# Reordering the first stage of an attention and expert-routing kernel: norms ahead, routing in pieces, splits read from PSUM

## The chip, the cores and the metric

One core of one Trainium2 chip. The metric is the device time of one execution in microseconds. Before the change it is 520.81 us, the median of 3 runs (520.51 to 521.76). The traces come from one profiled execution, which took 519.13 us; its span, from the first to the last instruction, is 517.4 us.

## The reference

The input x is 8 batches of 512 tokens with 128 channels. The reference computes `xn = layernorm(x)` and returns `x + attention(xn) + experts(xn)`.

- Attention: q, k and v are projections of xn with biases; 16 heads of 8 channels; `scores = q k^T * attn_scale`; a mask by chunks of 64 tokens hides later positions; softmax; weighted sum of v; an output projection.
- Experts: `logits = xn @ Wr` (8 experts), softmax, the two largest probabilities, scaled to sum 1. For each expert in turn the tokens that chose it are ranked by a running count over all 4096 tokens; the first 320 are kept, the others overflow, and a token that has overflowed is not eligible for later experts. Kept tokens go through `gelu(x W1 + b1) W2 + b2` of the expert with their weight; overflowing ones get the fallback `gelu(x fw1 + fb1) fw2 + fb2` in place of their sum.

All arithmetic is float32 in the reference.

## The kernel before

The engines are PE (matmul), DVE (elementwise), ACT (activations), POOL (elementwise and indirect DMA) and SP (DMA issue). Each runs its own instruction list in order; semaphores tie them. There are three stages, each a block of its own, and no engine starts a stage before all have ended the one ahead. All order is written out by hand.

**First stage (L257 to L659), by batches of four tiles of 128 tokens.** DVE takes statistics of x in four chunks of two batches (`statistics`), POOL raises the variance to the power -0.5 (`reciprocal_root`), DVE normalises into `xn_s` (`layer_norm`, L412) and POOL copies it to `xn_all` (`keep`). PE transposes (L621) into the one bank `pt`, ACT copies to `xnT`. PE projects q and k (L632) into two banks `pq` and the routing logits (L635) into `pl`. DVE adds bias and scale into `qs` (L439, L442). Each of q and k is then split into three bf16 parts: ACT rounds `qs` to part 0 (L563), DVE subtracts it into `rem` (L450), ACT rounds that to part 1 (L569), DVE subtracts again to part 2 (L456). SP stores the parts to `qp_d` and `kp_d` (L306) and `xnT` to `xnT_d` (L299). On odd batches the fallback of that batch runs too: `fb_first` (L603, four chunks), gelu on ACT (L554), `fb_second` (L613, four tiles) on PE, and a bias add on DVE (L464). The batches 1 to 6 run in a loop of two. After it SP issues 32 loads of `mq` and `mk` (`load_m`, 64 KB each) for the batches 0 and 1 and two of `xT2`, and DVE does the routing of all tokens: softmax, the two maxima with masks, and the shares (L501 to L524).

**Second stage (L739 to L1221).** For each batch PE computes scores of two bf16 parts for 20 slots (`products`, L1091, and `masks`, L1100) into three pairs of banks. 14 slots are copied by ACT (L1038) and halved by DVE, 6 are reduced by DVE (L841). They give the row maxima, used as shifts. In the first four batches the fallback of the even batches runs between slots, in the last four the experts. In batch 0 DVE also ranks the tokens: for each expert `eligible` (L963, L965), two small matmuls on PE (`rank`, L1192), and `overflow` (L955 to L960), then the slots (L973 to L993). POOL waits for them and scatters the rows of `xn_all` to `xg_d` with 64 indirect DMAs (L807), two for each tile. SP's order is: the expert weights 0 and 1; for the batches 2 and 3 `load_m`, when two batches before is done, and xT2; `load_qk` of the third stage for the batches 0 and 1; `load_m` of 4 and 5; two xT2; a wait for all scatters; then the rows of the experts (L755).

**Third stage (L1288 to L1588).** Attention proper on three parts, POOL gathers the expert rows, and the result is stored.

## Time and profile before

| | |
|---|---|
| median of 3 runs | 520.81 us (520.51 to 521.76) |
| the profiled execution | 519.13 us |
| its span | 517.4 us |
| PE busy | 424.2 us (82%) |
| DVE busy | 377.1 us (73%) |
| ACT busy | 345.4 us (67%) |
| POOL busy | 241.5 us (47%) |
| DMA queue of SP | 56.08 MB, 44.4% of 16 engines |
| mean granted TensorE clock | 0.915 |

A busy share is a mean over the whole span. Where an engine stood idle, the profile names the instruction that released it. The timeline's rows carry the start, the time, the engine, the line and the tiles; SPq is SP's issue of a DMA, not its transfer. PE records of float32 count two passes for each matmul.

### The profile page before, as it was taken

The numbers are of one execution on the slowest core, as the hardware profiler recorded it, in microseconds if no ns is written. First come the engines' busy times: TensorE is split into PE (matmuls) and PEld (weight loads), VectorE is DVE, ScalarE is ACT, GpSimd is POOL, SyncE is SP. The second block draws the span as 40 slices with busy tenths as digits, with TensorE's granted clock in tenths as the row PEclk, the third lists the DMA queues.
The fourth block names the chain that finished last, engine by engine and source line by source line (L and its number), as shares of the span: only waits on it lengthen the run. The fifth ranks groups of instructions, "written<-read, shape, count | busy, mean of one in ns | idle before, by whom it ended". The sixth has DMA issues, their size and how long they took to land. (4 is left out here: it accounts for less than half of the span.)

```text
span 517.4 us, 10491 instructions
## 1 busy us (share of the span) xinstructions
PE 424.2 (82%) x3350; PEld 222.5 (43%) x3350; DVE 377.1 (73%) x809; ACT 345.4 (67%) x411; POOL 241.5 (47%) x243
## 2 busy tenths in 40 slices
PE   1799991489887941888999957999999999999994
PEld 0456661235525420544655533344444444344442
DVE  4988866488978760788887883867667767776774
ACT  2367860278767640657788747888878887888780
POOL 7631120017777778783000007754727563655670
PEclk9999996569979785888999987999999999999997
DMA  7555566804258885024363101083757374747001
GB/s 192 211 192 195 195 234 176 168 1 135 72 145 146 145 148 120 2 67 127 94 147 111 45 15 30 18 178 69 163 110 165 67 150 95 156 106 136 22 2 42
DMA packets 45599, 59.40 MB, mean 115 GB/s; under 512 B 9514, under 2 KB 37628, under 8 KB 44396
## 3 DMA queue, kind: packets, MB, share of 16 engines
q1 hardware_dynamic: 40316, 56.08, 44.4%
q0 software_dynamic: 4096, 2.62, 2.5%
q10 hardware_dynamic: 1152, 0.26, 0.3%
q8 instruction: 19, 0.31, 0.3%
q14 instruction: 16, 0.13, 0.1%
HBM read 44.00 MB, written 20.71 MB: 125 GB/s over the span
## 5 line engine op out<-in xcount | busy, mean ns | idle before, releaser
L1382 ACT ACTIVATE pb<-ps 128x1024 f32<-128x1024 f32 x160 | 155.3, 1025 | 30.4 <-PE ps L1504 30.4
L1038 ACT ACTIVATE cp<-pm 128x1024 bf16<-128x1024 f32 x112 | 111.1, 1022 | 64.1 <-PE pm L1100 55.6
L1417 DVE TENSOR_TENSOR pb<-pb,keep_min 128x512 f32<-128x512 f32 (+1 forms) x160 | 106.5, 677 | 57.3 <-ACT pb L1382 56.9
L1504 PE MATMUL ps<-qT,kT 74*128 74x384 bf16 (+3 forms) x512 | 95.1, 305 | 4.3 <-ACTq L1372 1.9
L807 POOL DMA_INDIRECT xg_d<-xn_all,idx x64 | 65.6, 1025 | 65.1 <-DVEq L995 45.9
L841 DVE TENSOR_REDUCE blkmax<-pm 128x8 f32<-128x1024 f32 x48 | 58.5, 1220 | 42.8 <-PE pm L1100 42.4
L1522 PE MATMUL po<-pb,v_s 128*32 128x512 f32 (+3 forms) x1024 | 88.5, 441 | 1.0 <-DVE pb L1417 0.7
L1348 POOL DMA_INDIRECT g<-y_d,idx_s x64 | 70.9, 1107 | 23.9 <-issue 17.1
L1091 PE MATMUL pm<-mk,mq 32*128 32x128 bf16 (+3 forms) x512 | 44.8, 323 | 34.0 <-PEq L257 16.1
L1504 PEld LDWEIGHTS ps<-qT,kT 74*128 74x128 bf16 x512 | 37.7, 98 | 76.0 <-ACT pb L1382 47.0
L1100 PE MATMUL pm<-hide,ident_bf 128*128 128x256 bf16 (+1 forms) x320 | 50.0, 271 | 0.0
L850 DVE TENSOR_TENSOR half<-cp 128x512 bf16<-128x512 bf16 x112 | 46.3, 454 | 0.0
L1091 PEld LDWEIGHTS pm<-mk,mq 32*128 32x128 bf16 x512 | 12.7, 93 | 71.3 <-issue 36.3
L1356 POOL TENSOR_TENSOR g<-g,wgt 128x512 f32<-128x512 f32 x16 | 18.3, 1144 | 47.9 <-DMA g<-y_d,idx_s 46.5
L1325 POOL MEMSET v_s<- 128x1760 f32 x1 | 1.6, 1565 | 73.1 <-POOLq L739 73.1
L1522 PEld LDWEIGHTS po<-pb,v_s 128*32 128x32 f32 x1024 | 22.4, 109 | 28.7 <-issue 21.6
L1100 PEld LDWEIGHTS pm<-hide,ident_bf 128*128 128x128 bf16 x320 | 21.2, 101 | 26.4 <-issue 25.9
L1174 PE MATMUL ph<-xgT,w_s 128*128 128x320 f32 x64 | 25.5, 506 | 7.1 <-DVE y_s L936 4.0
L1184 PE MATMUL ph<-w_s,hT 128*128 128x128 f32 (+1 forms) x192 | 26.9, 278 | 0.0
L1141 PE MATMUL ph<-xT,fw_s 128*128 128x512 f32 x32 | 21.7, 771 | 3.2 <-DVE yfb_all L942 3.2
L1184 PEld LDWEIGHTS ph<-w_s,hT 128*128 128x128 f32 (+1 forms) x192 | 23.0, 173 | 1.1
L1043 ACT ACTIVATE hT<-ph,bT 128x320 f32<-128x320 f32 x32 | 16.6, 530 | 9.3 <-PE ph L1174 9.2
(145 smaller groups left out, 585.6 us busy)
## 6 DMA issues: line engine op xcount, KB each, us to landing
qT<-qp_d SPq DMA_DIRECT2D x24, 384.0 KB
kT<-kp_d SPq DMA_DIRECT2D x24, 384.0 KB
mq<-qp_d SPq DMA_DIRECT2D x64, 64.0 KB
mk<-kp_d SPq DMA_DIRECT2D x64, 64.0 KB
w_s<-in_L_ffn_W_dram SPq DMA_DIRECT2D x16, 256.0 KB, 3.1
qp_d<-parts SPq DMA_DIRECT2D x8, 384.0 KB, 2.6
kp_d<-parts SPq DMA_DIRECT2D x8, 384.0 KB, 3.1
xT<-xnT_d SPq DMA_DIRECT2D x12, 256.0 KB, 3.7
```

What stands on the lines that cost most here:

```text
L807: pool.indirect_dma_start(out=xg_d[:, :], out_offset=bass.IndirectOffsetOnAxis(ap=idx[:, a, t:t + 1], axis=0), in_=xn_all[:, t, :], in_off ...
L841: dve.tensor_reduce(blkmax[:, n % 2, s * 8:s * 8 + 8], pm[:, bank:bank + 2, :].rearrange("p a (b c) -> p (a b) c", c=P), AX.X, ALU.max).th ...
L850: dve.tensor_tensor(half[:, y // HY, y % HY, :, :], cp[:, (n * NY + y) % NCP, :, 0:P // 2], cp[:, (n * NY + y) % NCP, :, P // 2:], ALU.max ...
L1038: act.activation(cp[:, y % NCP, :, :], pm[:, bank:bank + 2, :].rearrange("p a (b c) -> p (a b) c", c=P), ACT.Copy).then_inc(b_cp, 1)
L1091: pe.matmul(pm[:, bank + b, at * P:(at + m) * P], mq[rows, n % 2, hg, qt * P:(qt + 1) * P], mk[rows, n % 2, hg, kt * P:(kt + m) * P], star ...
L1100: mm = pe.matmul(d, ident_bf[:, :], hide[:, :].unsqueeze(1).to_broadcast([P, 1 if s < 8 else 2, P]), start=False, stop=True, skip_group_ch ...
L1184: mm = pe.matmul(py[0:n, 0, s * P:(s + 1) * P], hT[:, j, c, s0:s0 + n], w2_s[:, j, c, :], start=(c == 0), stop=(c == FC - 1))
L1348: pool.indirect_dma_start(out=g1[:, slot, a, j, :], out_offset=None, in_=y_d[:, :], in_offset=bass.IndirectOffsetOnAxis(ap=idx_s[:, slot, ...
L1382: act.activation(pb[:, r, :], ps[:, s:s + 2, :].rearrange("p a c -> p (a c)"), ACT.Exp).then_inc(a_e, 1)
L1417: dve.tensor_tensor(v, v, m, ALU.min).then_inc(a_m, 1)
L1504: mm = pe.matmul(o, kT[0:SROWS, k % 2, h, kt * P:(kt + 1) * P], qT[0:SROWS, k % 2, h, 0:nq], start=(c0 % 512 == 0), stop=True, skip_group_ ...
L1522: mm = pe.matmul(po[W * a:W * (a + 1), r, 0:nq], v_s[:, k % 2, v0:v0 + W], pb[:, ring((k, g, u)), c0:c0 + nq], start=(kt == 3 and half == ...
```

## The change

The first stage is written anew; the second loses the ranking, and the third is the same. What it does:

- The chunks of x are batch 0, batch 1, and then three pairs. `fw1` and `fw2` are loaded after the third chunk, the broadcast rows last.
- DVE and POOL normalise two tiles of each batch each, straight into `xn_all`; `xn_s` and the copy on POOL go. `xnT` holds all batches, so its stores don't gate later batches.
- The scale goes into the q weights and the q bias once (`scale_q`), so the projections come out scaled. ACT adds the bias while it rounds part 0 straight from PSUM, DVE makes the remainder straight from PSUM; `qs` goes. `pq` has three banks.
- The transposes and the logits of all batches are done by the time batch 3 is split. All logits stay in one bank, and the routing reads them from there.
- The routing is cut in pieces between the four operations of each split: shift of the logits in batch 3, probabilities, maxima and shares in batch 4, the ranks of four experts in each of batches 5 and 6, the slots in batch 7. The rank matmuls stand between fallback pieces on PE.
- The fallback of batches 0 to 3 is done here, in 32 pieces spread over PE's list; batches 4 to 7 follow in the second stage.
- SP issues `load_m` of slot 0 behind the stores of batch 3, of slot 1 behind those of batch 4, and xT2 behind those of batch 5.
- POOL fills the ones rows of `kT` at the end of its list.

```diff
-                for k in range(2):
-                    sp.wait_ge(s_st[k], 64 + 1)
-                    load_m(sp, k)
-                for k in range(2):
-                    sp.wait_ge(s_st[k], 64 * (B // 2) + 1)
-                    sp.wait_ge(s_xst[k], 16 * (B // 2) + 1)
-                for j in range(2):
-                    sp.dma_start(xT2[:, j, :], xnT_d[:, 2 * j * T:(2 * j + 1) * T]).then_inc(s_xl[j], 16)
+                for n in range(2):
+                    store_xnT(n)
+                for n in range(B):
+                    for m in (2 * n + 2, 2 * n + 3):
+                        if m < B:
+                            store_xnT(m)
+                    store_parts(n)
+                    if n in (3, 4):
+                        sp.wait_ge(s_st[n - 3], 64)
+                        load_m(sp, n - 3)
+                    if n == 5:
+                        sp.wait_ge(s_xst, 16 * B)
+                        for j in range(2):
+                            sp.dma_start(xT2[:, j, :], xnT_d[:, (B // 2 + j) * T:(B // 2 + j + 1) * T]).then_inc(s_xl[j], 16)
...
+                def normalise(n):
+
+                    dve.wait_ge(s_rs, CHUNK_OF[n] + 1)
+                    for t in range(n * TPB, n * TPB + HALF):
+                        dve.tensor_scalar(xn_all[:, t, :], x_all[:, t, :], mv[:, t:t + 1, 0], rstd[:, t:t + 1],
+                                          ALU.subtract, ALU.mult).then_inc(s_xn, 1)
+
+                def rest_of(n, m):
+
+                    col = BQC if m == 0 else BKC
+                    dve.wait_ge(s_p1, 2 * n + m + 1)
+                    dve.wait_ge(s_qk, 2 * n + m + 1)
+                    if n:
+                        dve.wait_ge(s_p3, 2 * (n - 1) + m + 1)
+                    dve.scalar_tensor_tensor(out=rem[:, m, :], in0=pq[:, pa_bank(n, m), :], scalar=bT[:, col:col + 1],
+                                             in1=parts[:, n % 2, m, 0, :], op0=ALU.add, op1=ALU.subtract).then_inc(s_r1, 1)
...
+                def ranks(e):
+                    if e > 0:
+                        overflow(e - 1)
+                    if e < E:
+                        eligible(e)
+
+                def split(n, at, end):
+                    rest_of(n, 0)
+                    at[0]()
+                    rest_of(n, 1)
+                    at[1]()
+                    last_part(n, 0)
+                    at[2]()
+                    last_part(n, 1)
+                    at[3]()
+                    end()
...
+                statistics(0)
+                statistics(1)
+                normalise(0)
+                scale_q()
+                statistics(2)
+                normalise(1)
+                dve.wait_ge(s_bcr, 16 * 4)
+                split(0, (nothing, lambda: normalise(2), lambda: normalise(3), nothing), lambda: statistics(3))
+                split(1, (nothing, lambda: normalise(4), lambda: normalise(5), nothing), lambda: statistics(4))
+                split(2, (nothing, lambda: normalise(6), lambda: normalise(7), nothing), nothing)
+                split(3, (nothing, nothing, nothing, shift_logits), lambda: fallback_out(0))
+                split(4, (probabilities, lambda: largest(0), lambda: largest(1), shares), nothing)
+                split(5, tuple(lambda e=e: ranks(e) for e in range(0, 4)), lambda: fallback_out(1))
+                split(6, tuple(lambda e=e: ranks(e) for e in range(4, 8)), lambda: fallback_out(2))
+                split(7, (lambda: ranks(E), chosen_slots, kept_slots, skip_others), nothing)
+                fallback_out(3)
...
+                def first_parts(n):
+
+                    if n >= 2:
+                        act.wait_ge(s_st[n % 2], 64 * (n // 2))
+                    for m, col in ((0, BQC), (1, BKC)):
+                        act.wait_ge(s_qk, 2 * n + m + 1)
+                        act.activation(parts[:, n % 2, m, 0, :], pq[:, pa_bank(n, m), :], ACT.Identity,
+                                       bias=bT[:, col:col + 1]).then_inc(s_p1, 1)
...
+                second_parts(2)
+                copy_xnT(6)
+                copy_xnT(7)
+                first_parts(3)
+                second_parts(3)
+                gelus(1, (0, 1))
+                first_parts(4)
                 act.wait_ge(s_z, 1)
                 act.activation(pr[:, :, :], tmp[:, :, :], ACT.Exp).then_inc(s_e, 1)
+                second_parts(4)
+                gelus(1, (2, 3))
+                first_parts(5)
+                second_parts(5)
+                gelus(2, (0, 1))
+                first_parts(6)
+                gelus(2, (2, 3))
+                second_parts(6)
+                first_parts(7)
+                gelus(3, (0,))
+                second_parts(7)
+                gelus(3, (1, 2, 3))
...
+                transpose_xn(0)
                 pe.wait_ge(s_wl, 16)
                 pe.wait_ge(s_wtc, 2)
+                pe.wait_ge(s_sq, 2)
+                transpose_xn(1)
+                for m in range(2):
+                    project(0, m)
+                route_logits(0)
+                route_logits(1)
+                project(1, 0)
                 pe.wait_ge(b_w, 32)
+                transpose_xn(2)
+                piece(0)
+                transpose_xn(3)
+                piece(1)
+                project(1, 1)
...
+                def step(n, pieces, ranks):
+                    project(n + 1, 0)
+                    piece(pieces[0])
+                    project(n + 1, 1)
+                    for at, i in enumerate(pieces[1:]):
+                        if at < len(ranks):
+                            rank(ranks[at])
+                        piece(i)
+
+                step(3, (6, 7, 8, 9, 10), ())
+                step(4, (11, 12, 13, 14, 15), ())
+                pe.wait_ge(s_const, 5)
+                step(5, (16, 17, 18, 19), (0, 1, 2))
+                rank(3)
+                step(6, (20, 21, 22, 23), (4, 5, 6))
+                rank(7)
+                for i in range(24, 4 * (FC + TPB)):
+                    piece(i)
```

## Rows read from the trace of the kernel before

**Rows 1.** Windows, the seam: stretch, length, busy time of each engine, PEclk, DMA share, GB/s.

```profile
79.30:95.20 15.90, 0.00 (x0) 0.00 (x0) 7.83 (x22) 0.00 (x0) 0.00 (x0) 0.57 0.75 144
```

**Rows 2.** Timeline at the seam (start, us, engine, line, operation), and a page row.

```profile
77.65 0.88 SPq L243 DMA_DIRECT2D mq<-qp_d  x1
...
87.47 0.18 DVE L524 TENSOR_TENSOR rsm<-rsm 128x32 f32<-128x32 f32 x1
...
93.86 0.83 SPq L315 DMA_DIRECT2D xT<-xnT_d  x2
...
95.29 0.62 PE L1091 MATMUL pm<-mk,mq 32*128 32x512 bf16 x4 [16.06 <-PEq L257]
...
kp_d<-parts SPq DMA_DIRECT2D x8, 384.0 KB, 3.1
```

**Rows 3.** Timeline, PE's groups of the first stage.

```profile
15.56 3.75 PE L632 MATMUL pq<-xnT,wT 128*128 128x512 f32 x4 [0.89 <-ACT xnT L547]
...
33.34 1.88 PE L632 MATMUL pq<-xnT,wT 128*128 128x512 f32 x4
...
35.06 0.95 PE L635 MATMUL pl<-wr_s,xnT 128*128 128x8 f32 x8
...
37.73 0.60 PE L621 MATMUL pt<-ident,xn_s 128*128 128x128 f32 x4
...
70.46 3.87 PE L603 MATMUL ph<-xnT,fw_s 128*128 128x512 f32 x8
...
75.39 3.84 PE L613 MATMUL py<-fw_s,hfb 128*128 128x128 f32 x32 [1.06 <-ACT hfb L554]
```

**Rows 4.** Groups by form, 0 to 130 us: busy, mean ns, idle before.

```profile
L456 DVE TENSOR_TENSOR parts<-rem,parts 128x512 bf16<-128x512 f32 x16 | 10.4, 690 | 7.3 <-ACT parts L569 7.3
L554 ACT ACTIVATE hfb<-ph,bT 128x512 f32<-128x512 f32 x16 | 10.2, 689 | 0.3 <-PE ph L603 0.2
...
L412 DVE TENSOR_SCALAR xn_s<-x_all,mv,rstd 128x128 f32 x24 | 6.6, 339 | 0.0
...
L439 DVE TENSOR_SCALAR qs<-pq,bT,scale_s 128x512 f32<-128x512 f32 x8 | 6.4, 805 | 0.2
...
L554 ACT ACT_TABLE_LOAD x3 | 3.8, 1283 | 0.1
```

**Rows 5.** Timeline, DVE's routing: its first steps, two rank steps, the slots.

```profile
79.87 0.41 DVE L506 TENSOR_REDUCE rsm<-route 128x32 f32<-128x256 f32 x1
...
101.49 0.19 DVE L955 SCALAR_TENSOR_TENSOR ovf<-ph,elig 128x32 f32<-128x32 f32 x1 [0.33 <-PE ph L1193]
...
102.74 0.19 DVE L955 SCALAR_TENSOR_TENSOR ovf<-ph,elig 128x32 f32<-128x32 f32 x1 [0.33 <-PE ph L1193]
...
110.95 0.18 DVE L973 TENSOR_SCALAR rsm<-rsm 128x32 f32<-128x32 f32 x1
...
113.55 0.27 DVE L993 CAST idx<-rsm 128x32 int32<-128x32 f32 x2
```

**Rows 6.** Timeline, SP's first loads for batch 2 and batch 3.

```profile
120.64 0.33 SPq L243 DMA_DIRECT2D mq<-qp_d  x1
...
141.18 0.31 SPq L243 DMA_DIRECT2D mq<-qp_d  x1
```

**Rows 7.** The scatters by tile, then timeline and windows before the first expert.

```profile
L807 POOL DMA_INDIRECT xg_d<-xn_all,idx x64: 970/972/1833, 114.8 to 198.6; - x64
...
195.69 0.90 SPq L780 DMA_DIRECT2D xT<-xnT_d  x2
...
197.08 0.61 PE L1091 MATMUL pm<-mk,mq 32*128 32x512 bf16 x4 [10.10 <-DMA mk<-kp_d]
...
206.34 0.98 PE L1161 MATMUL ph<-ident,route 128*128 128x128 f32 x3 [8.12 <-DMA route<-xg_d]
...
198.00:202.00 4.00, 0.23 (x3) 0.00 (x0) 0.00 (x0) 1.02 (x1) 3.43 (x4) 0.50 0.66 129
202.00:206.00 4.00, 0.00 (x0) 0.00 (x0) 0.00 (x0) 0.00 (x0) 3.20 (x4) 0.50 0.18 47
```

More of the change, by code:

```diff
@@ new lines, in store_parts @@
+                def store_parts(n):
+                    sp.wait_ge(s_p3, 2 * n + 2)
+                    sp.wait_ge(s_p2, 2 * n + 2)
+                    sp.wait_ge(s_p1, 2 * n + 2)
+                    for d, blocks, m, first, part, some in ((qp_d, QBLOCKS, 0, 0, 1, 1), (qp_d, QBLOCKS, 0, 1, 0, NPARTS),
+                                                            (kp_d, NPARTS, 1, 0, 0, NPARTS), (qp_d, QBLOCKS, 0, 4, 0, 2)):
+                        sp.dma_start(d[(n * blocks + first) * P:(n * blocks + first + some) * P, :].rearrange("(j p) t -> p j t", p=P),
+                                     parts[:, n % 2, m, part:part + some, :]).then_inc(s_st[n % 2], 16)
@@ L572, in _ @@
-                copy_xnT(0, 0)
-                batch(0, 0)
-                act.wait_ge(s_xgz, 32)
-                with act.Fori(0, B // 2 - 1) as i:
-                    for k in (1, 2):
-                        batch(i, k)
-                batch(B // 2 - 1, 1, last=True)
+                copy_xnT(0)
+                copy_xnT(1)
+                act.wait_ge(s_sq, 2)
+                first_parts(0)
+                second_parts(0)
+                copy_xnT(2)
+                copy_xnT(3)
+                first_parts(1)
@@ L618, in transpose_xn, with piece @@
-                def transpose_xn(n, k):
-                    pe.wait_ge(s_xn, n + 1)
+                    for c in range(FC):
+                        mm = pe.matmul(py[:, 0, t * P:(t + 1) * P], hfb[:, c, t * P:(t + 1) * P],
+                                       fw2_s[:, c, :], start=(c == 0), stop=(c == FC - 1))
+                    if t == TPB - 1:
+                        mm.then_inc(s_y, 1)
+                def piece(i):
+                    f, j = divmod(i, FC + TPB)
+                    if j < FC:
+                        fb_first(f, j)
+                    else:
+                        fb_second(f, j - FC)
@@ L1046, in _ @@
                 for n in range(B // 2):
-                    slots = FB1 if n else FB1_0
+                    slots = FB1
                     for t in range(NS):
```

503 lines of the change are left out of this document (214 added, 289 removed).

## Prediction

> **What bounds the kernel now.** The page's engine shares are a mean over three stages with different limits, so I read the stages first, by windows, and then the timeline at their seams. Three places can change with this edit.
>
> First, the seam after the first stage. From 79.3 to 95.2 us PE does nothing at all and its granted clock falls to 0.57 [rows 1]. The timeline names the two reasons [rows 2]: SP issues the 32 loads of mq and mk one after another from 77.65 on, reaches the two xT2 loads at 93.86, and PE's first product of the second stage starts at 95.29; beside it DVE does routing until 87.65. So SP's queue sets the end, and behind it DVE is late next, 7 us earlier.
>
> Second, batch 0 of the second stage. SP's first load of batch 2 waits for the 20 slots of batch 0, and that of batch 3 for those of batch 1: 120.64 and 141.18 [rows 6]. Batch 0 took 25.3 us (120.64 - 95.29), batch 1 20.5. The difference is the eight rank round trips on DVE and PE, and PE at its lower level after the gap.
>
> Third, the first expert. The 64 scatters start at 114.8 and the last at 198.6 [rows 7], 1.33 us apart; PE then stood idle 8.1 us until the gathered rows landed at 206.3. In 202 to 206 the DMA engines are 0.18 busy: it is the scatters, not the transfers, that end this wait. Ahead of it PE waited 10.1 us for mk of batch 4 (197.08), with the DMA queue full; that wait I expect to stay.
>
> Inside the first stage PE is nearly full: 16 projections, 8 logits, 8 transposes and 16+16 fallback pieces of 0.94, 0.95, 0.60, 0.97 and 0.96 us [rows 3] are 58.3 us as durations (neighbours overlap by about 0.16, so some 53 start to start), between 15.56 and 79.23. At the beginning two projections take 3.75 us, later 1.88: the early ones ran at the lower level (1.2 against 2.4 GHz).
>
> **The change part by part.** All on the profile's scale (span 517.4, execution 519.13).
>
> *SP's 32 loads moved* into the stores of batches 3 and 4: 16.2 us leave the seam (77.65 to 93.86). In their new place each 16 take 8.1 us. Those of slot 0 follow the stores of batch 3 (about 44.5 to 52.6), and the stores of batch 4 are ready only at about 58: free. Those of slot 1 (60.6 to 68.7) hold back the stores of batch 5, ready at 65.6, by 3 us; on these waits ACT's first part of batch 7, needed by DVE at about 75. They land near 74, so it fits with 1.5 us to spare. Without the loads and the routing the stage can't end before its PE work and the last stores: about 80.5.
>
> *Splits from PSUM, half the norms on POOL.* DVE loses 16 qs operations of about 0.8 (12.4 us) [rows 4] and half the norms (16 of 32 at 0.34, 5.4); the remainder now reads PSUM, so I price it as the qs operation, 0.8, not as the 0.69 of the SBUF operation (bounds 0.69 and 0.9). ACT's first part reads PSUM; its price lies between 0.6 and 0.7, next to the gelu of the same shape, 0.69. POOL's tensor_scalar is in no row; even at twice DVE's 0.34 two of them take 1.4 us for a batch, beside DVE's norms of the batch and ahead of their use, and I set it at nothing; the far bound is that DVE's norms wait for them, 1.4 for each of batches 2 to 7, 8 us, of which only what PE then waits for counts (in E). The loop's table loads of 1.28, two for each of its three passes, go; I count 3 (gelu, exp, gelu) in their place. Nothing of ACT is late in the first half.
> The Trainium skill (ScalarE: Activation LUTs, What ACT_TABLE_LOAD costs) adds a drain of about 1.38 us to each switch. By that rule the tail below would be up to 2.8 us longer, two switches being on it; here the idle time before the 16 gelus is 0.3 us in all, three loads included [rows 4], which leaves no room for a drain, so I go by the row.
>
> *Start.* x comes in smaller first pieces, but PE's order puts the transposes of batch 1 ahead of the first projection, and DVE does the statistics of batches 2 and 3 before that norm. I get 15.0 for the first projection against 15.56 now (bounds 12.5 and 17: DVE's first remainder also waits for the broadcast rows, which now are issued last).
>
> *Front, to all logits in PSUM.* 8 projections, 8 logits, 6 transposes and 6 pieces are about 21.5 us start to start; some 2.5 us more because the first 5 us run at the lower level, and about 2 us of waits for norms and copies of xnT (pt is one bank, ACT has second parts in front of its copies): 15.0 + 26 = 41. Bounds 38 and 44.
>
> *Tail, from 41.* The routing now sits in DVE's queue between splits, and it goes through ACT: exp stands behind two gelus that wait for PE's pieces 8 and 9, behind two first parts, and needs a table. 41.1 + two projections and pieces to about 47.1, first parts 1.3, table 1.28 and exp 0.4 (as a 256-column step of DVE, 0.41): 50.0. DVE from there: routing 79.87 to 87.66 in the old place is 7.8 [rows 5], with one remainder 0.8 and two last parts 1.4: 60.0. Split of batch 5: 3.0, four rank steps (1.25 apart with 0.33 of waiting before; the first is half a step) 3.7, fallback 0.7: 67.4. Split of batch 6: 3.0 + 4.4 + 0.7: 75.5. Split of batch 7 to its last part: remainders 1.6, last rank 0.6, slots 1.9 (110.95 to 113.82 is 2.9 with the piece that comes after), last parts 1.4, waits 0.5: 81.5. Its four stores: issue at SP's pace of 0.48 (16.2 us for 34) 1.9, landing 3.1, seam 0.6 (93.86 + 0.83 to 95.29) [rows 2]: 87. Meanwhile PE waits for ACT at the second gelus of fallback 1, about 5 us, then for the rank steps; its last pieces end near 84, so PE is close behind. Result: the second stage starts at 87 instead of 95.3, 8.3 us earlier. Bounds: 80.5 as above, and 92 if PE's stop near 50 puts it to the lower level (the five us of pieces behind it cost double) on the way to the ranks. I take 87, the sum itself.
>
> *Second stage, batch 0* without ranks: at best as batch 1, 20.5, a gain of 4.8; at worst PE restarts at its lower level after a shorter idle, 2. I take 4.
>
> *Scatters earlier.* They start with the stage and take 84.8 us: they end, in today's clock of the second stage after batch 0, at 120.6 - 20.5 + 84.8 = 185 instead of 199.6. SP then issues the rows right behind the xT2 loads (195.69, two of 0.45), at 196.6, not 203.7. The rows can't land before what is queued; the DMA engines were still 0.66 busy in 198 to 202 and nearly idle after [rows 7], so about 201.5 against 206.3. Bounds: 2 (queue drains late) and 7 (scatter traffic gone makes mk of batch 4 land earlier too); I take 5. The Trainium skill (DMA: Bandwidth & Descriptors, Queues, rings and completion order) says that descriptors of one row are consumed in ring order; by that the rows land behind batch 5's loads, the cap I use, and by landing alone (about 3 us after issue) the gain would be 6.7.
>
> *Third stage*: unchanged, and it starts only when all of the second has ended; it moves as a block.
>
> Sum: 8.3 + 4 + 5 = 17.3. 519.13 - 17.3 = 501.8 for one execution; the median before is 1.7 above the profiled one, so 503.5.
>
> **The rivals.**
> A, the tail doesn't chain: DVE finds its inputs ready, PE is the bound and the stage ends at 80.5 to 83. For it: PE is the full engine now; against: exp behind ACT's gelus and eight round trips in DVE's order. 14 + 4 + 5 = 23: 498. Chance 0.27.
> B, the rows' gain is lost: the scatters end early but the DMA queue, busy to 201 us, holds the rows and mk as long as before. 8.3 + 4 + 0.5: 508. Chance 0.12.
> C, the tail is worse: PE drops to the lower level around its wait at 50 and reaches the rank steps late, DVE waits for it in each. The seam moves to about 93: 2.3 + 4 + 5 = 11.3: 509.5. Chance 0.10.
> D, the other side: PE never rises for long in the new first stage, because waits for ACT and DVE are spread over it. The price is one us for each us of work at the lower level. The second stage must start later than 95.3 + 9 = 104.3 for a loss, 17 us of PE's 53 at half rate on top of the forecast. With 25 us so: 87 + 25 = 112, 520.8 + 16.7 - 9: 528.5. For it: two projections at 3.75; PE's level fell in the gap. Against: in the existing loop, whose groups also wait for ACT and DVE, they take 1.88 at 33 us. Chance 0.04.
> E, the loads as moved break the order: DVE's norms wait for POOL's and slot 1's loads hold batch 5's stores beyond the slack, the 8 us at the seam are lost, and the gain is only that of batch 0 and the rows, 9: 512. Chance 0.04.
>
> The forecast itself has 0.43. Faster by over 0.3% (1.6 us, what a measurement here can tell from none) 0.94, within it 0.02, slower 0.04. Range: A reaches 495, C and E 512; 495 to 512.
>
> **What would show it.** Right: mq and mk issues of slots 0 and 1 within 44 to 69 us in SP's queue; PE's first mk product near 87; exp near 49 with a table load before it, and a PE wait for hfb near 50 to 55; last store of parts near 84; batch 0 at 20.5 to 23 us; the scatters' last start before the end of batch 3, and PE's wait for the gathered rows at 2 to 4 us, with the 10 us for mk still there. Wrong: a first product before 83 (A) or after 90 (C, D), or the 8 us wait unchanged (B). What I am least sure of is the tail's 46 us: it is a chain through three engines of which no row shows the new order.

## The result and the profile after

The changed kernel takes 504.78 us (median of 4 runs, 500.97 to 509.84) beside 520.66 (4 runs, 519.54 to 521.76) before: ratio 0.967, 95% interval 0.958 to 0.976. Medians in this document are of all executions, while ratios and their intervals leave out those more than 1.5% above the fastest of their kernel, so a ratio can lie below the quotient of the medians (0.970 here) and rest on few executions (for c1 on three of six). Forecast were 503.5 and a range of 495 to 512. The profiled execution took 500.97 us, span 499.1 (before 519.13 and 517.4), so the working of the prediction, made for one execution, is to be held against 18.3 us of span. That execution is the fastest of the four; the medians are 15.9 apart.

The timeline of the changed kernel's first stage and of the seam behind it (start, us, engine, line, operation; in brackets the idle time before it and what ended it):

```profile
14.17 3.52 PE L712 MATMUL pq<-xnT,wT 128*128 128x512 f32 x4
17.53 1.85 PE L718 MATMUL pl<-wr_s,xnT 128*128 128x8 f32 x16
...
45.24 1.06 SPq L243 DMA_DIRECT2D mq<-qp_d  x1
...
47.80 1.26 ACT L608 ACTIVATE parts<-pq,bT 128x512 bf16<-128x512 f32 x2
...
49.08 1.28 ACT L646 ACT_TABLE_LOAD   x1
...
50.37 0.42 ACT L646 ACTIVATE route<-route 128x256 f32<-128x256 f32 x1
...
56.17 2.08 PE L687 MATMUL py<-fw_s,hfb 128*128 128x128 f32 x8 [5.37 <-ACT hfb L621]
...
61.27 1.05 SPq L243 DMA_DIRECT2D mq<-qp_d  x1
...
76.30 1.27 ACT L608 ACTIVATE parts<-pq,bT 128x512 bf16<-128x512 f32 x2 [3.80 <-DMA qp_d<-parts]
...
81.34 0.69 DVE L444 TENSOR_TENSOR parts<-rem,parts 128x512 bf16<-128x512 f32 x1
...
82.09 5.47 PE L687 MATMUL py<-fw_s,hfb 128*128 128x128 f32 x32 [0.78 <-ACT hfb L621]
...
83.50 0.64 SPq L312 DMA_DIRECT2D qp_d<-parts  x1
87.59 0.69 DVE L450 TENSOR_TENSOR yfb_all<-py,bc 128x512 f32<-128x512 f32 x1 [4.73 <-PE py L687]
...
88.76 0.40 PE L1144 MATMUL pm<-mk,mq 32*128 32x512 bf16 x4 [1.20 <-PEq L257]
```

PE's idle time at the seam was 16.06 us [rows 2]; it is 1.20 now. The 32 loads of mq and mk stand at 45.24 to 53.5 and 61.27 to 70.8 in SP's queue. The last stores are issued by 84.14 and the DMA engines are idle from 87 on (share 0.00 in 87.00 to 87.50), but PE is not through: its last 32 products run in part at the lower level (granted clock 0.50 from 83 to 85; 5.47 us, where the same 32 took 3.84 before [rows 3]) and end at 87.56. DVE's bias add waits for them (87.59 to 88.28), and the second stage follows. So the seam is set by PE, its level and the add behind it, not by the stores.

The second stage of the changed kernel: SP's first loads for batches 2 and 3 (before [rows 6]), the scatters, PE's two waits ahead of the first expert (before [rows 7]), and windows (stretch, length, busy time and count of PE, PEld, DVE, ACT, POOL, then PEclk, DMA share, GB/s):

```profile
107.09 0.34 SPq L243 DMA_DIRECT2D mq<-qp_d  x1
...
130.06 0.31 SPq L243 DMA_DIRECT2D mq<-qp_d  x1
...
L924 POOL DMA_INDIRECT xg_d<-xn_all,idx x64: 971/972/1402, 89.4 to 173.0; - x64
...
183.96 0.61 PE L1144 MATMUL pm<-mk,mq 32*128 32x512 bf16 x4 [9.13 <-DMA mk<-kp_d]
...
184.46 0.38 SPq L871 DMA_DIRECT2D route<-xg_d  x1
...
190.81 0.99 PE L1214 MATMUL ph<-ident,route 128*128 128x128 f32 x3 [5.70 <-DMA route<-xg_d]
...
94.00:107.00 13.00, 11.91 (x112) 7.16 (x110) 9.58 (x15) 9.82 (x12) 9.95 (x11) 1.00 0.15 49
110.00:115.00 5.00, 4.92 (x17) 1.72 (x18) 2.36 (x5) 2.59 (x3) 3.77 (x5) 0.50 0.60 155
186.00:190.00 4.00, 0.00 (x0) 0.00 (x0) 0.00 (x0) 0.00 (x0) 3.21 (x4) 0.50 0.93 191
```

Batch 0 takes 18.3 us (107.09 - 88.76) instead of 25.3, batch 1 takes 23.0 instead of 20.5. The scatters end at 174, long before they are needed, and PE still waits 5.70 us for the gathered rows: the first was issued at 184.46 and PE starts on them 6.3 us later, with the DMA engines 0.93 busy (before, 0.18 in that wait [rows 7]).

The 18.3 us, by where the second and third stage start and by the milestones between: seam 6.5 (95.29 to 88.76); batches 0 to 3, 5.6 (91.7 us, now 86.1, from the second stage's start to SP's next mq load: 187.00 before, 174.86 now); the wait for mk 1.0 (10.10 to 9.13); the wait for the rows 2.4 (8.12 to 5.70); the batches with experts 1.9 and the third stage 0.9, neither of which the change touches.

### The profile page after: what moved, and what is told of

It reads as the page before. It is cut to its first block and busy times, and to the rows that moved or that the text cites. A ratio compares the mean times of both kernels' runs of the same rounds, so it can differ in the third digit from the quotient of the medians.

```text
span 499.1 us, 10164 instructions
## 1 busy us (share of the span) xinstructions
PE 425.9 (85%) x3350; PEld 223.4 (45%) x3350; DVE 354.9 (71%) x772; ACT 340.2 (68%) x406; POOL 246.3 (49%) x252
## 5 line engine op out<-in xcount | busy, mean ns | idle before, releaser
L1460 DVE TENSOR_TENSOR pb<-pb,keep_min 128x512 f32<-128x512 f32 (+1 forms) x160 | 105.3, 669 | 58.9 <-ACT pb L1425 58.4
L1144 PE MATMUL pm<-mk,mq 32*128 32x128 bf16 (+3 forms) x512 | 43.5, 315 | 19.3 <-DMA mk<-kp_d 9.1
L1153 PE MATMUL pm<-hide,ident_bf 128*128 128x256 bf16 (+1 forms) x320 | 48.5, 265 | 0.0
L1153 PEld LDWEIGHTS pm<-hide,ident_bf 128*128 128x128 bf16 x320 | 20.9, 100 | 25.3 <-issue 24.7
L687 PE MATMUL py<-fw_s,hfb 128*128 128x128 f32 x128 | 20.7, 326 | 6.2 <-ACT hfb L621 6.2
L687 PEld LDWEIGHTS py<-fw_s,hfb 128*128 128x128 f32 x128 | 19.6, 238 | 9.2 <-ACT hfb L621 8.1
```

Source lines behind the costliest of these rows:

```text
L687: mm = pe.matmul(py[:, 0, t * P:(t + 1) * P], hfb[:, c, t * P:(t + 1) * P], fw2_s[:, c, :], start=(c == 0), stop=(c == FC - 1))
L1144: pe.matmul(pm[:, bank + b, at * P:(at + m) * P], mq[rows, n % 2, hg, qt * P:(qt + 1) * P], mk[rows, n % 2, hg, kt * P:(kt + m) * P], star ...
L1153: mm = pe.matmul(d, ident_bf[:, :], hide[:, :].unsqueeze(1).to_broadcast([P, 1 if s < 8 else 2, P]), start=False, stop=True, skip_group_ch ...
L1460: dve.tensor_tensor(v, v, m, ALU.min).then_inc(a_m, 1)
```

## The experiments

Each is an edit of the changed kernel, run on several chips, each time with the kernel before beside it. For each run the table has PE's first product of the second and of the third stage (us), the span of the profiled execution, and the median of all executions of that kernel; the ratio is to the kernel before on the same chip, with its 95% interval.

| kernel | second stage | third stage | span | median | ratio |
|---|---|---|---|---|---|
| before | 95.29 | 312.19 | 517.4 | 520.8 | |
| changed | 88.76 | 294.75 | 499.1 | 504.8 | 0.967 (0.958 to 0.976) |
| a0_same | 88.73 | 296.64 | 501.9 | 505.8 | 0.957 (0.949 to 0.966) |
| a1_loads_end | 100.02 | 305.87 | 511.4 | 513.7 | 0.983 (0.975 to 0.991) |
| a4_routing_end | 96.52 | 303.49 | 512.0 | 513.8 | 0.985 (0.978 to 0.991) |
| a2_gelu_before_exp | 92.72 | 301.22 | 507.8 | 509.0 | 0.981 (0.973 to 0.989) |
| a3_scatter_late | 93.34 | 308.06 | 512.7 | 514.3 | 0.983 (0.977 to 0.990) |
| b1_qk_late | 92.75 | 300.49 | 506.0 | 509.7 | none worked out |
| b2_qk_late_rows_early | 93.26 | 294.68 | 503.5 | 497.8 | 0.956 (0.949 to 0.963) |
| c3_b2_again | 93.93 | 294.59 | 499.8 | 498.3 | 0.957 (0.952 to 0.963) |
| d1_front_fill | 85.82 | 292.34 | 501.4 | 504.7 | 0.963 (0.953 to 0.972) |
| c1_qk_after_m | 91.36 | 287.84 | 497.1 | 496.5 | 0.946 (0.940 to 0.952) |
| c2_qk_after_m_front_fill | 89.72 | 288.05 | 492.9 | 496.2 | 0.950 (0.943 to 0.957) |
| e1_both_ends_fill | 89.78 | 293.16 | 502.2 | 501.7 | 0.958 (0.953 to 0.964) |

In a1, a4 and a2 theory 1 is the forecast's: SP's queue set the old seam, and a chain through ACT and DVE ends the new first stage. Theory 2 is another rival in each of them, and in the other runs both theories are about something else; each expectation says what they are.

### a0_same: the changed kernel again

No edit; five rounds on another chip.

> The changed kernel as it is, once more. Its four times so far lie apart (500.97, 501.8, 507.77, 509.84), those of before within 2.3 us. Theory 1: the spread is the kernel's own, from TensorE's level in stretches with gaps, so again times between 500 and 510, median 502 to 506, and the profile's stretches at the lower level are elsewhere than in the first one. Theory 2: the two long times were an accident of that chip and hour; then all lie within 1.5 us of 501.5. In both the second stage starts at 87 to 90 us.

Measured: 505.83 us (496.92 to 509.45, 6 runs; the kernel before beside it 517.95 to 526.15, 11 runs). The profiled execution repeats the first one to 0.1 us up to the second stage (exp at 50.46, first product at 88.73) and is 2.8 us longer in all (207.9 us instead of 206.0 from the second to the third stage). The spread is theory 1's; that the stretches at the lower level would lie elsewhere did not come true in the first stage. So the spread of some 9 us seen at first is not an accident of one chip; the kernel before has one of 8 on this chip as well, which its first three executions (520.51 to 521.76) had hidden. Its cause is taken up in d1, c3 and e1.

### a1_loads_end: the 32 loads back at the end of the first stage

```
-                    if n in (3, 4):
-                        sp.wait_ge(s_st[n - 3], 64)
-                        load_m(sp, n - 3)
...
                 for k in range(2):
+                    sp.wait_ge(s_st[k], 64)
+                    load_m(sp, k)
```

> Undoes one part: the 32 loads of mq and mk stand again at the end of the first stage's list on SP, all else as in the changed kernel. Theory 1 (the sum of the prediction: SP's queue set the seam): last stores issued near 83, then 16.2 us of issues, second stage at 100 to 102 instead of 88.8, time 511 to 515 against 501 to 505. Theory 2 (the loads were covered, the gain came from the shorter first stage): start before 94, time at most 507.

The timeline, PE's last products of the first stage, SP's first such load and PE's first product of the second stage:

```profile
81.59 3.84 PE L687 MATMUL py<-fw_s,hfb 128*128 128x128 f32 x32 [0.78 <-ACT hfb L621]
...
84.08 0.66 SPq L243 DMA_DIRECT2D mq<-qp_d  x1
...
100.02 0.61 PE L1144 MATMUL pm<-mk,mq 32*128 32x512 bf16 x4 [14.60 <-PEq L257]
```

Measured: the second stage starts 11.3 us later, and the median is 513.74 (511.23 to 519.55), 8 above a0_same's on the same chip, all of whose executions are shorter. The old idle time is there again, 14.60 us against 16.06 [rows 2]: with the rest of the change in place, the place of the loads is worth 8 to 11 us. The seam as a whole had moved by 6.5 only, so this is not a share of the 18.3: without the move the new first stage ends 4.7 us later than the old one (100.02 and 95.29).

### a4_routing_end: the routing in one piece after the splits

```
-                split(4, (probabilities, lambda: largest(0), lambda: largest(1), shares), nothing)
+                split(4, (nothing,) * 4, nothing)
...
+                probabilities()
+                largest(0)
+                largest(1)
+                shares()
...
+                for e in range(E + 1):
+                    ranks(e)
```

PE's rank steps go behind its last piece in the same way.

> Undoes the pieces: probabilities, maxima, shares, ranks and slots all stand behind the last split on DVE, the rank matmuls behind the last fallback piece on PE; shift and exp stay where they are. Theory 1 (the tail is a chain through three engines and DVE has waits into which the pieces fit): second stage at 95 to 99, time 6 to 10 us longer. Theory 2 (DVE is simply full and only its sum counts): second stage within 2 us of 88.8, time the same.

Measured: second stage at 96.52, 7.8 us later than in the changed kernel, in the expected stretch of 95 to 99; median 513.82 (511.49 to 515.83), 8 above a0_same's. DVE's last operation on the slots ends at 95.92, PE's last rank step at 92.56. So both moves are needed: with the loads gone, DVE's routing is late next, as the first reading of the seam had it [rows 2], and with the ranks in this stage too it comes at nearly the old time. The two runs together take away more (19 us of start) than the seam gained, so their sizes can't be added.

### a2_gelu_before_exp: ACT's gelus of fallback 1 ahead of exp

```
+                gelus(1, (2, 3))
                 act.wait_ge(s_z, 1)
                 act.activation(pr[:, :, :], tmp[:, :, :], ACT.Exp).then_inc(s_e, 1)
                 second_parts(4)
-                gelus(1, (2, 3))
```

> ACT does the last two gelus of fallback 1 before exp instead of after it. Then PE doesn't stand idle for 5.4 us before piece 12 (50.8 to 56.2) and keeps its upper level in the pieces behind. Theory 1 (the tail of the first stage is the chain through DVE's routing): exp and all of DVE behind it come 1.5 us later, PE's free time gains nothing, the second stage starts 0 to 2 us later than 88.8 if the front is as in the first profile. Theory 2 (PE is the bound of the tail): start 4 to 8 us earlier, at 81 to 85, time 4 to 8 us shorter.

Measured: exp at 54.75 instead of 50.37 and the second stage at 92.72, 4.0 us later; median 509.0, 4 higher. Of the 4.4 us at exp some 2.8 come from ahead of the edit: PE's level was lower from 35 to 40 us (granted clock 0.54 in that window, 1.00 in the changed kernel), and DVE's fallback output of batch 0 stands at 48.27 instead of 45.49. The run to hold it against is b1 below, whose first stage is not edited and had the same fall: 0.53 in that window, that output at 48.18, exp at 53.06, the second stage at 92.75, median 509.71. Against b1 exp comes 1.7 us later, and the start and the median are the same. So PE lost its wait of 5.37 us and nothing was gained by that, as theory 1 has it, and theory 2 (4 to 8 us earlier) is out. But the 1.7 us at exp did not reach the end either. In both runs PE's last 32 products wait for ACT's last gelus (until 86.05 here, 85.68 in b1), and in b1 these and the piece ahead of them took longer (5.86 and 1.95 us, here 5.47 and 1.13).

### a3_scatter_late: the scatters held back until batch 0 has its slots

```
                 pool.wait_ge(s_ix, 1)
+                pool.wait_ge(b_s, NS)
```

> Undoes the early start of the scatters: POOL waits for the 20 slots of batch 0 before its 64 scatters, as they started before the change, all else as in the changed kernel. Theory 1 (the scatters ended the wait for the first expert before the change, the DMA queue ends it now): they start near 107, the last near 191, rows land near 197 instead of 190.8, PE's wait is 11 to 13 us instead of 5.7, time 5 to 7 us longer. Theory 2 (the DMA queue is the limit in both): rows within 1.5 us of 190.8, time the same.

The timeline: the first logits, the scatters, and PE's wait for the gathered rows:

```profile
17.52 3.42 PE L718 MATMUL pl<-wr_s,xnT 128*128 128x8 f32 x16
...
L925 POOL DMA_INDIRECT xg_d<-xn_all,idx x64: 971/972/1889, 112.6 to 197.3; - x64
...
202.05 0.98 PE L1215 MATMUL ph<-ident,route 128*128 128x128 f32 x3 [11.55 <-DMA route<-xg_d]
```

Measured: median 514.3 (509.92 to 514.99), 8.5 above a0_same's, in place of the 5 to 7 expected. Only 6 us of it are the scatters (the wait is 11.55 instead of 5.70). 4.6 were there when the second stage began (93.34), before the held instruction, and the first row above shows where they arose: the same 16 logits took 3.42 us, at the lower level, instead of 1.85. The two traces agree to 0.1 us up to 17.5 us. By the durations of its products PE went up to the upper level at about 25 us in a3, in the changed kernel at 17.5; all logits were in PSUM at 46.6 instead of 41.9.

### b1_qk_late: the third stage's first loads moved behind the batches with experts

In SP's order the loads of qT and kT for batches 0 and 1 of the third stage (twelve of 384 KB, 4.6 MB, issued from 137.89 on) stand ahead of mq/mk of batches 4 and 5. Here they go out in six pairs, one with each of experts 2 to 7, behind the store of an earlier expert.

```
-                sp.wait_ge(s_clq, 4)
-                sp.wait_ge(s_xgz, 32)
-                for k in range(2):
-                    load_qk(sp, k, k, a_ld[k])
                 next_m(4)
                 next_m(5)
...
                     store_y(e - 2)
+                    if e == 2:
+                        sp.wait_ge(s_clq, 4)
+                        sp.wait_ge(s_xgz, 32)
+                    qk, qa = divmod(e - 2, NPARTS)
+                    ... (one qT and one kT load)
```

> The 12 loads of qT and kT for the third stage go from before the loads of batch 4's mq and mk to behind the expert weights and rows, one pair for each of the experts 2 to 7. All else as in the changed kernel. Theory 1 (two waits in a row, for mk of batch 4, 9.1 us, and for the gathered rows, 5.7 us, are both set by the same full DMA queue): the wait for mk goes, that for the rows grows to 10 to 12 us, since SP still issues them behind batch 5's loads at 184; they land at 187 instead of 190.8; time 3 to 5 us shorter. Theory 2 (mk waits for something else): the wait for mk stays and the time is the same.

Measured: PE's wait for mk (9.13) is gone, but the wait for the gathered rows is 10.57 instead of 5.70, and the third stage starts 207.7 us after the second instead of 206.0; median 509.7 (503.93 to 511.66), no gain where 3 to 5 us were expected. The two waits stand in a row on one queue: with the first gone, the rows, issued behind batch 5's mq/mk loads, are what PE meets. The first expert still came 98.3 us after the start of the second stage instead of 102.1, but from it to the third stage 109.4 us passed instead of 103.9: the loads among the experts cost what their new place had saved, and more.

### b2_qk_late_rows_early: b1, and the rows issued ahead of batch 5's loads

```
                 next_m(4)
+                sp.wait_ge(s_sc, 16 * TOPK * NT)
+                expert_rows(0)
+                expert_rows(1)
                 next_m(5)
...
-                sp.wait_ge(s_sc, 16 * TOPK * NT)
-                expert_rows(0)
-                expert_rows(1)
```

> As b1_qk_late, and the wait for the scatters with the rows of the experts 0 and 1 stands before the loads of batch 5. The last scatter ends near 174, rows issued by 176.5 and landed by 179. Theory 1: no wait for mk, 3 to 5 us for the rows, the second half of the second stage starts 11 us earlier than in the changed kernel, time near 490 to 493. Theory 2 (the loads of qT and kT among the experts' transfers cost as much as they saved): PE waits for expert weights or rows later, time within 3 us of the changed kernel.

Measured: 497.8 us (495.68 to 505.57), 7 below the changed kernel, although its second stage started at 93.26 in the profile; 490 to 493 were expected. The third starts 201.4 us after the second (changed kernel 206.0, a0_same 207.9). The rows could go ahead only because the scatters end early (93.9 to 179.1 here): in the changed kernel they had ended 10 us before the rows were issued. Of a lead of 9.5 us at batch 6's loads 4.6 are left at the third stage. Where the rest went, by a window and a timeline row of b2:

```profile
255.00:265.00 10.00, 6.37 (x58) 4.57 (x56) 6.34 (x12) 6.04 (x8) 0.00 (x0) 0.97 1.08 198
...
263.46 0.64 PE L1219 MATMUL ph<-ident,route 128*128 128x128 f32 x3 [3.00 <-DMA route<-xg_d]
```

The DMA engines are full from 225 to 265 us (shares 1.01, 0.95, 1.01, 1.08 in the four windows), and the next pair of experts waits for its rows.

### d1_front_fill: PE kept busy ahead of the first logits

```
+                for j in range(2):
+                    pe.matmul(py[:, 0, 0:P], ident[:, :], ident[:, :], start=True, stop=True)
                 transpose_xn(0)
...
+                for j in range(8):
+                    pe.matmul(py[:, 0, 0:P], ident[:, :], ident[:, :], start=True, stop=True)
                 transpose_xn(1)
```

> PE does 2 and 8 products more, into a bank that nobody reads, where it waits for the first two batches' norms (7.3 to 8.3 and 9.4 to 13.3 us). Two profiles of the same front showed TensorE's upper level from 17.5 us in one and from 25.2 us in the other, with all logits 4.7 us later in the second. Theory 1 (the level in the front makes the kernel's long and short times): the upper level comes by 17 us in every run, the long times of 508 to 510 go, median 498 to 502, spread under 5 us. Theory 2 (the spread comes from the later stages): median and spread as without, 502 to 506 and about 9 us.

Measured: the first logits at 15.31 in 1.85 us, exp at 48.88, the second stage at 85.82, 2.9 us earlier; the median of 504.65 (497.45 to 508.33) is that of the changed kernel. The gain of the front is real in the profile and lost behind it: here the third stage lasts 209.1 us, in the first profile of the changed kernel 204.4. That is theory 2: with the filling in place the executions still spread over 11 us, so most of the spread comes from behind the front. That the front adds to the spread of one kernel is not shown (see c3).

### c1_qk_after_m: each qT/kT pair behind the mq/mk loads, not ahead

As b2, with the pairs moved behind `next_m(6)` and `next_m(7)` in the loop over experts (there are six pairs, where the expectation says four). The order changes for the pairs of experts 3 and 5 alone, the two that have mq/mk loads beside them.

> b2 with one difference: each of the four pairs of qT/kT loads of the third stage stands behind that expert's mq/mk loads (batches 6 and 7) rather than ahead of them. Theory Q (order in SP's queue decides): the mq/mk loads of batch 7 come 1 to 2 us earlier, DVE's wait on PE L1158 in 255:265 (5.6 us in b2) falls to 2 to 3 us, and the third stage starts 198 to 200 us after the second rather than 201.4; time 2 us below b2's 497.8, 494 to 497. Theory R (the bytes of the full queue decide, whatever their order): third stage 201 to 202 us after the second, time 497 to 499.

The same window of c1 as the one of b2, and its first product of the third stage:

```profile
255.00:265.00 10.00, 8.90 (x77) 5.45 (x70) 8.33 (x15) 8.27 (x13) 0.00 (x0) 1.00 1.02 242
...
287.84 1.86 PE L1552 MATMUL ps<-qT,kT 74*128 74x512 bf16 x4 [2.06 <-ACTq L1420]
```

Measured: 496.5 us (490.98 to 503.07), ratio 0.946 (0.940 to 0.952). PE is busy for 8.90 of these 10 us, not 6.37, DVE waits 3.1 us for PE from 245 to 268 instead of 7.2, and the third stage starts 196.5 us after the second, 5 earlier than in b2, with the same bytes moved. Theory Q: the order in SP's queue decides, more strongly than expected (198 to 200). The runs below repeat both orders, c2 this one and c3 that of b2. Their rows for the same window, first c2, then c3:

```profile
255.00:265.00 10.00, 8.90 (x75) 5.21 (x74) 8.33 (x14) 8.29 (x12) 0.00 (x0) 1.00 1.02 241
```

```profile
255.00:265.00 10.00, 5.87 (x46) 3.74 (x44) 4.92 (x10) 5.18 (x7) 0.00 (x0) 0.83 1.01 197
```

From the first expert to the third stage c1 takes 106.2 us and c2 107.8, b2 110.6 and c3 111.9: 4.1 to 4.4 us in either pair. Over the whole second stage the second pair is only 2.3 us apart (198.3 and 200.7), since in c2 PE waited 8.84 us for the first rows and in c3 0.89. In the median it can't be told: c1's is 1.8 below b2's repeat on the same chip (498.26), with six executions of each, and the executions overlap (490.98 to 503.07 and 495.85 to 501.63).

### c2_qk_after_m_front_fill: c1 with d1's products

> c1 with ten short products of PE between the first transposes (as in d1), which fix the clock of the first logits. Theory F (the front's level moves the end): second stage at 86 to 89 us in the profile, against 93 in b2's, and a median 3 to 5 us below c1's. Theory L (the spread and the level of later stages hide it, as in d1, which was no faster than the changed kernel): median within 2 us of c1's, though the second stage starts at 86 to 89.

Measured: 496.19 us (490.74 to 500.3). Second stage at 89.72, just outside the expected 86 to 89, and the median within 0.3 us of c1's: theory L. Filling the front pays nothing that can be told in the median. The wait of 8.84 us for the first rows shows what limits this kernel next: the last scatter starts at 175.0 and SP issues the rows at 177.11. With the rows at the head of the queue POOL's scatters, 85 us long, end PE's wait again, as they did before the change.

### c3_b2_again: b2 unchanged

> b2 once more, unchanged, on the same chip as c1 and c2. If the front's level changes from run to run of one kernel, the second stage starts anywhere from 86 to 93 us here (b2 had 93.3) and the difference of third stage to second stays at 201 to 202; if the level is set by the kernel's text, it starts at 93 again.

Measured: 498.26 us (495.85 to 501.63). The second stage starts at 93.93, as in b2 (93.26), on another chip: in this text of the kernel PE came up late both times (first logits 3.42 us), as it came up at 17.5 us both times in the changed one (1.85 and 1.92 us). That fits the expectation's second case, but two executions of each are not a proof, and the lists of the first stage are the same in b2 and the changed kernel, so what decides it stays open. The third stage starts 200.7 us after the second, near the expected 201 to 202. Its length differs, 208.8 us in b2 and 205.2 here. Timeline and window of b2, then of c3:

```profile
301.63 1.59 PE L1570 MATMUL po<-pb,v_s 128*32 128x512 f32 x8
...
294.00:306.00 12.00, 10.43 (x48) 4.49 (x48) 4.33 (x9) 8.69 (x9) 9.19 (x11) 0.64 0.13 35
```

```profile
301.76 1.07 PE L1570 MATMUL po<-pb,v_s 128*32 128x512 f32 x8
...
294.00:306.00 12.00, 10.19 (x56) 4.83 (x56) 4.80 (x10) 9.51 (x10) 9.19 (x11) 0.78 0.14 35
```

Both start the third stage at the lower level, behind a wait of 6 us for DVE, and rise 4 to 5 us into it. In c3 PE stays up. In b2 it falls back after 4 us at the upper level and is down for 9 to 10 more: the same eight products take 1.59 us instead of 1.07. Windows of two microseconds from the start of the third stage show such a second fall in a2, c1 and d1 too (third stage 206.6, 209.3 and 209.1), and in a4 PE is down for the first 20 us (208.5). In a0, a1, a3, b1 and c2 there is one rise and no fall, and the stage takes 204.6 to 205.5; the changed kernel itself rises only after 9 us and takes 204.4. So PE's level in these first 20 us goes with a difference of 1 to 5 us, between two executions of one text (b2, c3) as well, 3.6 us there. It is the largest difference that the profiles of one text show; whether it makes the spread of the times is not shown, since only one execution of each run has a trace.

### e1_both_ends_fill: c2, and PE kept busy ahead of the third stage

```
+                pe.wait_ge(b_tc, B - 1)
+                for j in range(12):
+                    pe.matmul(ph[:, 1, :], ident[:, :], fw1_s[:, 0:T], start=True, stop=True)
                 transpose_shifts(B - 1)
```

> c2 with twelve further products of PE (ident by 512 columns, into a bank that is not read) in the 6.05 us in which PE waits for DVE's last block maxima at the end of the second stage. In c2, c1, b2 and its repeat the third stage begins at the lower level and gets to full speed 6 to 8 us in; in c1 and b2 it falls back for another 8 to 9 us, which makes that stage 209 us long instead of 205. Theory S (this step of the level at the third stage's start is the main part of the spread): full speed from the stage's first or second product, third stage 200 to 203 us in the profile, and the median 3 to 6 us below c2's 496.2, 490 to 493, with all runs within 5 us of each other. Theory T (the third stage is set by ScalarE there, PE's level adds little, and the spread has other places): third stage 204 to 205 us as in c2, median 495 to 497, spread 9 us as before.

The timeline of the filling and of what follows:

```profile
280.63 10.57 PE L1275 MATMUL ph<-fw_s,ident 128*128 128x512 f32 x24
291.04 0.22 PE L1181 MATMUL ph<-ident_bf,shift 128*128 128x128 bf16 x1
293.16 1.02 PE L1559 MATMUL ps<-qT,kT 74*128 74x512 bf16 x4 [1.90 <-ACTq L1427]
294.02 1.87 PE L1548 MATMUL pv<-wT,xT 128*128 128x128 f32 x8
```

Measured: 501.74 us (497.12 to 504.98), 5.5 above c2: a miss for both theories. Two errors. The twelve products are 24 passes of 0.44 us, 10.57 us in place of the wait of 6.05, so the third stage starts 5 us late. And PE does not stay up: it begins the stage at the upper level, falls within its first 2 us and is down for some 16 (the x8 products of L1548 take 1.87 us as in c2), third stage 209.0. Whether a shorter filling would hold the level was not tried. What the run does show is that being at the upper level when the stage begins is not enough, and it leaves open what decides the second fall.

## Why the prediction was right, point by point

*SP's 32 loads.* Placed at 44.5 to 52.6 and 60.6 to 68.7 by the forecast, found at 45.24 and 61.27. The slack of 1.5 us behind slot 1 was all used, and 0.5 more: slot 1's loads took 9.5 us and not 8.1, ACT waited 3.80 us for the stores of parts (76.30; 1.05 in a1, where no loads stand ahead of them) and DVE 0.47 for ACT. a1 gives the move its worth, 11.3 us of start.

*Splits, norms, tables.* The remainder from PSUM took 0.75 us (forecast 0.8), the first part 0.69 (0.6 to 0.7). What these splits, the shared norms and the larger `xnT` bring each by itself no run shows. These group rows of the changed kernel, 12 to 88 us (busy, mean ns, idle before), carry the rest:

```profile
L438 DVE SCALAR_TENSOR_TENSOR rem<-pq,bT,parts 128x512 f32<-128x512 f32 x16 | 12.0, 747 | 11.8 <-ACT parts L608 6.6 <-DMA bc<-in_L_attn_bo_dram 4.7
...
L362 POOL TENSOR_SCALAR xn_all<-x_all,mv,rstd 128x128 f32<-128x128 f32 x12 | 10.5, 882 | 0.3
...
L356 POOL TENSOR_TENSOR rstd<-vare,mhalf 128x8 f32<-128x8 f32 x3 | 5.0, 1666 | 10.9 <-DVE vare L421 10.9
```

POOL's norm takes 0.88 us where I had assumed at most twice DVE's 0.34, and PE waited 0.7 us in all for one: "nothing" was close enough. The Trainium skill (ScalarE: Activation LUTs, What ACT_TABLE_LOAD costs) adds a drain of about 1.38 us to a switch. The trace disagrees again: first part until 49.06, load at 49.08 for 1.28, exp at 50.37. There is no room for a drain at this switch: from the first of the two first parts to the end of exp 2.99 us passed, and the row's prices had given 2.98.

*Start and front.* First projection 14.17 (forecast 15.0), all logits at 41.9 (41). Right in sum, by luck in part: in a3, b2 and c3 the level came up later and moved all that follows by 4 to 5 us; in a3 all logits were there at 46.6, beyond the bound of 44.

*Tail.* Exp ended at 50.79 (50.0); DVE's shares done 60.5 (60.0); the fallback output behind the split of batch 5 at 69.7 (67.4) and behind that of batch 6 at 76.6 (75.5); last part at 82.03 (81.5). The forecast's chain through ACT and DVE met each of these to 2.3 us, and a4 moves the start by moving its members. a2 shows that it isn't tight: 1.7 us at exp did not reach the end. The start of the second stage came at 88.76 instead of 87, a gain of 6.5 and not 8.3. The term mis-sized is the last one, "PE's last pieces end near 84, so PE is close behind": they ended at 87.56, since they waited for the last gelus until 82.09 and then took 5.47 us, in part at the lower level, and DVE's bias add of 0.69 stands behind them. In a1 the same 32 products start at 81.59, take 3.84 us and end at 85.43: the level cost 1.6 of the 1.8 us by which the seam missed the forecast. A piece of rival C was true inside the forecast.

*Batch 0.* Expected gain 4 at 21.3 us, found 7.0 at 18.3, since PE went into the second stage after an idle time of 1.20 us and stood at 1.00 in 94 to 107. But batch 1 gave 2.5 back, with PE at 0.50 in 110 to 115, and the four batches together gained 5.6. I had taken the level as worth up to 2.8 and the ranks as the rest. How the 7.0 divides between the two no run shows.

*Scatters and rows.* Ending before the end of batch 3 was right (174). The gain was 3.4 (rows 2.4, mk 1.0), not 5; rival B was half true. The step that was off took the queue as drained at about 201.5 on the old clock: the rows were issued 19.2 us earlier than in the trace of before (184.46 against 203.7), but the 16 loads for batch 5 ahead of them only 12.1 (174.86 against 187.00), and the rows wait for what is queued. a3 says that later scatters would cost 6 us; b1 that the two waits add up; b2 that the rows, issued ahead of batch 5's loads, cut PE's wait to 3.15 us. The Trainium skill (DMA: Bandwidth & Descriptors, Queues, rings and completion order) says that each DMA engine consumes the descriptors of one issuing queue in ring order. The traces agree: 6.3 us from issue to landing behind 16 loads in the changed kernel, and in b2, with none of them ahead, PE starts on the rows 2.8 us after the first issue (181.23 to 184.07). So the cap that I used came from the right rule, with the queue's end placed too early.

*Third stage*, to "move as a block": its length was 204.4 here, 205.2 before, and up to 209.3 in the experiments that edit nothing in it. The forecast had no term for that. It also has the price of judging by one profile: 500.97 was the luckiest of four executions, and the sum of 17.3 us fits it (18.3) better than it fits the medians (15.9).

*Rivals.* A (start at 80.5 to 83) fell: 88.76. D and E fell: front at the upper level for most of its length, DVE's waits for POOL and slot 1 under a microsecond. B and C were each partly true and together cost 3.4 us (1.8 at the seam, 1.6 at the rows), which the first four batches (1.6 more than forecast), the batches with experts (1.9) and the third stage (0.9) made up. Of these the last two had no term in the sum: that the total came out within a microsecond is in part luck.

**A version that beats both.** c1 and c2 take 496.5 and 496.2 us: 24 us below the kernel before and 8 to 9 below the changed one, at ratios 0.946 and 0.950; b2 and its repeat, at 497.8 and 498.3, can't be told from them by the medians. c1 is the simpler of the two, with no filling: rows ahead of batch 5's loads, the third stage's loads spread over the experts behind mq/mk.

## What to carry to other kernels

When an early stage finishes sooner, look for the queue that now holds the profit: here the scatters came 26 us forward and the rows only 15, until their issue was moved ahead of 16 loads nobody needed yet. In a full DMA queue order the issues by when each is needed; the same bytes in another order were worth 4 us of the profile in two pairs of runs, though too little for the medians to show. And where TensorE waits for other engines at a stage's edges, judge a change of under 5 us by medians over many executions, with the spans of each stage beside them, never by one profile.

## What the hardware showed that was not expected

- The level of PE steps at different moments in nearly equal traces: up at 17.5 us in the changed kernel, at about 25 in a3 and b2, with the second stage's start 4.5 us later; and a second fall at the start of the third stage in b2 and not in c3, the same text, with a third stage 3.6 us longer. In either place the row durations tell the level. The column PEclk reads 1.00 over all of 13 to 27 us of a3, while its logits there take 3.42 us instead of 1.85: up to the first change that is recorded, that column can't be trusted.
- More work at the upper level was twice followed by a fall: a fast batch 0 (18.3 us) by a slow batch 1 (23.0), and twelve filling products at the upper level by some 16 us at the lower one (e1). That the one caused the other is not shown.
- POOL's TENSOR_TENSOR with a power on 128x8 elements takes 1.67 us, longer than the norm of 128x128 (0.88), with a sixteenth of the elements: between these two the size did not set the price.
